# Moving one normalisation, one inverse deviation and half of a scaled difference in the first step of a fused transformer block

**Profile.** How to read it: one execution, slowest core, us unless ns; L and a number is a source line. 1 busy time by engine, 2 the same in 40 slices (tenths; PEclk the granted TensorE clock), 3 DMA queues, 4 the chain that set the end, 5 groups by cost and what they waited for, 6 DMA issues and landing times.

```text
span 681.4 us, 8796 instructions
## 1 busy us (share of the span) xinstructions
PE 644.9 (95%) x2808; PEld 424.4 (62%) x2808; DVE 518.4 (76%) x1644; ACT 299.7 (44%) x508; POOL 159.9 (23%) x202
## 2 busy tenths in 40 slices
PE   6668799999999999999999999999989997999997
PEld 4444566666666766666666767666656665667664
DVE  7889867988778877988779887988764877267554
ACT  4605635543465345543464344543455433442321
POOL 2445221521143021520143021520150203110000
PEclk9759779999999999999999999999989999899999
DMA  7210300000300030000300030000200011000100
GB/s 240 62 31 1 94 1 0 1 8 9 109 0 1 15 108 2 0 3 15 109 1 0 17 100 10 1 0 16 78 0 0 16 42 37 1 0 16 46 6 27
DMA packets 29647, 20.89 MB, mean 31 GB/s; under 512 B 2144, under 2 KB 27680, under 8 KB 29600
## 3 DMA queue, kind: packets, MB, share of 16 engines
q1 hardware_dynamic: 29600, 20.33, 9.6%
HBM read 11.93 MB, written 4.19 MB: 24 GB/s over the span
## 4 chain that ended last, share of the span: by engine, by line
PE 79%; DVE 10%; ACT 5%; issue 2%; POOL 1%; ACTq 0%; DVEq 0%; POOLq 0%
PE psCY L540 17%; PE psAB L329 11%; PE psAB L331 9%; PE psAB L330 9%; PE psR L467 7%; PE psCY L529 5%; PE psR L429 3%; PE psR L434 2%; PE psR L483 2%; PE psP L408 2%; PE psR L425 2%; PE psR L358 2%; DVE un L969 1%; PE psR L490 1%; PE psP L372 1%
## 5 line engine op out<-in xcount | busy, mean ns | idle before, releaser
L768 ACT ACTIVATE g<-psAB 128x512 f32<-128x512 f32 x128 | 76.4, 597 | 172.7 <-PE psAB L331 171.6
L540 PE MATMUL psCY<-hid,w 128*128 128x512 f32 (+1 forms) x288 | 148.9, 605 | 0.1
L1176 DVE TENSOR_TENSOR gu<-psAB,g 128x512 f32<-128x512 f32 x128 | 87.9, 687 | 71.3 <-ACT g L768 39.8
L329 PE MATMUL psAB<-h_h,w_h 128*128 128x512 f32 x256 | 131.3, 513 | 0.0
L331 PE MATMUL psAB<-h_l,w_h 128*128 128x512 f32 x256 | 102.1, 399 | 0.0
L330 PE MATMUL psAB<-h_h,w_l 128*128 128x512 f32 x256 | 101.7, 397 | 0.0
L1185 DVE TENSOR_TENSOR hid<-psCY,gu 128x512 f32<-128x512 f32 x128 | 88.0, 687 | 10.1 <-PE psCY L529 8.0
L329 PEld LDWEIGHTS psAB<-h_h,w_h 128*128 128x128 f32 x256 | 48.8, 190 | 31.6 <-issue 19.5
L467 PE MATMUL psR<-gf,f 128*128 128x512 f32 x128 | 64.0, 591 | 0.0
L731 ACT ACTIVATE gf<-psAB,f1bias 128x512 f32<-128x512 f32 x64 | 43.1, 686 | 42.6 <-PE psAB L331 30.7
L330 PEld LDWEIGHTS psAB<-h_h,w_l 128*128 128x128 f32 x256 | 49.0, 191 | 20.3 <-issue 14.1
(11 more groups left out here) (227 smaller groups left out, 1101.2 us busy)
## 6 DMA issues: line engine op xcount, KB each, us to landing
xa<-in_x SPq DMA_DIRECT2D x16, 256.0 KB, 4.1
xb<-in_x SPq DMA_DIRECT2D x16, 256.0 KB, 4.4
Xo<-X SPq DMA_DIRECT2D x8, 512.0 KB, 3.2
out<-o SPq DMA_DIRECT2D x16, 256.0 KB, 2.3
X<-in_w1T SPq DMA_DIRECT2D x1, 512.0 KB, 4.7
Xo<-in_w3T SPq DMA_DIRECT2D x1, 512.0 KB, 5.5
w<-in_w2T SPq DMA_DIRECT2D x1, 512.0 KB, 6.3
y<-in_sel SPq DMA_DIRECT2D x1, 512.0 KB, 5.3
```

What stands on the lines that cost most here:

```text
L329: pe.matmul(out, w_h, x_h, start=start, stop=False)
L540: pe.matmul(psY[:, :], w2[rows, uu, :], hid[rows, n % 3, :], start=(n % ALLU == 0), stop=(n % ALLU == ALLU - 1)).then_inc(w2_ps, 1)
L768: act.activation(g[:, n % 2, :], psA[:, :], ACT.Silu).then_inc(silu_done, 1)
L1176: dve.tensor_tensor(gu[:, n % 2, :], psB[:, :], g[:, n % 2, :], ALU.mult).then_inc(gu_ready, 1)
```

**Starting point.**

| | before |
|---|---|
| time, median of 3 runs | 681.45 us (679.61 to 683.44) |
| time of the profiled execution | 683.17 us |
| span of its profile | 681.4 us |
| TensorE (PE) busy | 644.9 us, 95% |
| VectorE (DVE) busy | 518.4 us, 76% |
| ScalarE (ACT) busy | 299.7 us, 44% |
| GpSimd (POOL) busy | 159.9 us, 23% |

**Computes.**

```python
h = _layernorm(x) * (1 + ca) + sa
# attention block on h
x_norm = _layer_norm(h, ln1_w, ln1_b)
Q = elu(_linear(x_norm, q_w, q_b)) + 1.0
K = elu(_linear(x_norm, k_w, k_b)) + 1.0
V = _linear(x_norm, v_w, v_b)
attn = _causal_linear_attn(Q, K, V)
h = h + _linear(attn, o_w, o_b)
g = gelu(_linear(_layer_norm(h, ln2_w, ln2_b), f1_w, f1_b))
x = x + ga * (h + _linear(g, f2_w, f2_b))
# mixture on the modulated norm of x
h = _layernorm(x) * (1 + cb) + sb
comb = ...            # top 4 of 16 experts, from the top 2 of 4 groups
y = einsum('tei,edi,te->td', silu(h @ w1) * (h @ w3), w2, comb)
x = x + gb * (y + shared_expert(h))
```

**Patch.** All of it acts in the first pass of the loop.

- `u1` of step 1 is computed by VectorE (`p_norm`, after the statistics of x of step 2), no longer by ScalarE in pairs of tiles between the gelus.
- On GpSimd, `inv_std("h", 1)` goes ahead of the four gated sums, and a wait for both halves of `u1` stands between them. The sums, `hb` and `inv_std("x", 2)` follow in the old order.
- `m_u` of step 2 is split: its first half stays in slot 6, its second goes to slot 9, ahead of `m_h(m, 1)`.

```diff
@@ ScalarE
-            def p_norm_tiles(p, first):
-
-                act.wait_ge(shift_done["h"], p + 1)
-                act.wait_ge(kT_ready, 2 * p)
-                act.wait_ge(qT_ready, 2 * p)
-                for k in (first, first + 1):
-                    last = act.activation(u1[:, k // TILES, k % TILES, :], h[:, k // TILES, k % TILES, :], ACT.Identity,
-                                          scale=rstd["h"][:, k:k + 1], bias=shift["h"][:, k:k + 1])
-                if first % TILES:
-                    last.then_inc(u1_ready, 1)
...
                         for i in range(2 * FC):
                             a_gelu(s, i)
-                            if c is None and i in (3, 4, 6, 7):
-                                p_norm_tiles(p, 2 * (3, 4, 6, 7).index(i))
@@ GpSimd
                             pool.wait_ge(s_wlo, len(SPLITS))
+                            inv_std("h", 1)
+                            pool.wait_ge(u1_ready, 4)
...
                         a_mix(s, 1)
                         if c is None:
-                            inv_std("h", 1)
                             p_hb(s, p, 0)
                             p_hb(s, p, 1)
                             inv_std("x", m)
@@ VectorE
-            def m_u(m):
+            def m_u(m, halves=(0, 1)):
 
                 dve.wait_ge(mv_done["x"], m + 1)
-                for q in range(2):
+                for q in halves:
...
+            def p_norm(p):
+
+                dve.wait_ge(rstd_done["h"], p + 1)
+                dve.wait_ge(qT_ready, 2 * p)
+                dve.wait_ge(kT_ready, 2 * p)
+                for q in range(2):
+                    normalise(u1, h, "h", q).then_inc(u1_ready, 1)
...
                         if m is not None:
                             for i in range(2 * FC):
                                 m_stats(m, i)
+                            if c is None:
+                                p_norm(p)
...
                     if c is None and n == MLP_SLOT:
-                        m_u(m)
+                        m_u(m, (0,))
...
                     if c is None and n == 9:
+                        m_u(m, (1,))
                         m_h(m, 1)
```

**Effect.** Change in run time: +0.62%.

The changed kernel takes 686.69 us (median of 8 runs, 685.86 to 687.20). The kernel before takes 682.32 us beside it (8 runs, 679.61 to 684.05). The ratio is 1.0062 with a 95% interval of 1.0042 to 1.0082, so the change costs about 4.2 us. The profiled execution took 686.01 us with a span of 684.2 us.

The account below looks back on a forecast made before the run. First pass bound by waits over MLP, X, its norm on VectorE and routing, not TensorE. Late gated sums put the power of x at 71.1 us, the norm of X 3.1 us later: 684.5 us, range 681.2 to 687.5 us.

Parts of the forecast that it names:

- a delay forecast 0.5 us too long: First pass, VectorE: the norm of X was forecast to start near 76.7 us, 3.1 us later than before.
- a term of 1.9 us that was put at nothing: From the norm of X to the routing: the prediction added no further delay, saying the routing has little slack.
- The gain: First pass: MLP ends one to three us sooner without ScalarE's 3.36 us wait; mean of h about 1.5 us forward.
- The chain to the norm of X: GpSimd's sums, hb and power of x (71.1 us), then VectorE's h and X: norm starts near 76.7 us, 3.1 us later.
- The four sums: GpSimd's gated sums, now behind u1: forecast at 1.3 us each, ending near 66.1 us.
- the power with two products ahead of it: GpSimd, behind hb (near 68.8 us): power of x, 1.75 us, with two products, forecast to end near 71.1 us.
- The moved half of u and the second half of h: VectorE: half of 2.16 us and 1.11 us, forecast to fit in the norm's 2.3 us wait for its power.
- The step that missed: Behind the norm of X: the routing has little slack to take up the 3.1 us delay.
- a way by which the time might be saved: TensorE, at granted clock 0.50 from 79 to 92 us, absorbs the delay or gets a better clock: 681 us.

**Why the prediction was right in direction and range, and short in size.**

The prediction was 684.5 us, between 681.2 and 687.5 us, with slower by over 0.5% as the likeliest of the three by little. Measured were 686.69 us against 682.32 us: a ratio of 1.0062 (1.0042 to 1.0082), a loss of 4.2 us where 3.1 us was forecast. The interval reaches below 0.5%, so that the loss is over 0.5% is likely and not certain. That the time fell into the range owes something to luck: a delay forecast 0.5 us too long stands against a term of 1.9 us that was put at nothing.

**The main cause.** GpSimd reaches four gated sums only after the power of h and the wait for u1, at 60.12 us and not at 48.79 us, when it had nothing else to do. What stands behind them, the sum of h and the output bias (hb) and the power of x of step 2, ends at 69.82 us and not at 65.17 us. VectorE needs that power for the first half of h of step 2, waits 2.83 us for it, and holds the second half of the sum X behind it. So the norm of X and the routing start late, while TensorE has nothing to do. With GpSimd's order of before and all else of the change kept, the kernel took 682.56 us, ratio 1.0008 (0.9990 to 1.0026), so the loss was gone. With that one half of h moved behind the second X, and GpSimd as late as in the changed kernel, it took 683.61 us, ratio 1.0008 (0.9988 to 1.0028). With GpSimd's order and wait put into the kernel before, where u1 comes from ScalarE and the wait lasts 6.25 us, it took 688.99 us, ratio 1.0100 (1.0069 to 1.0131). With the change whole but for GpSimd's wait for u1, it took 684.89 us, ratio 1.0039 (1.0018 to 1.0060), so the wait is at most a part of the loss (the interval overlaps with that of the change). But the order put alone into the kernel before cost nothing (682.16 us, ratio 0.9992, 0.9977 to 1.0007): the shares of order and wait do not simply add up.

**The gain: right, and worth nothing behind that wait.** The prediction held that the MLP would end sooner and that h of step 1 would no longer share time with the gated sums. The eight tiles of h took 2.18 us where they took 3.70 us, ScalarE's 3.36 us of waiting between the gelus were gone, and the last step of the MLP started 1.88 us sooner (65.77 us after, 68.33 us before, each counted from the start of u of step 1, at 44.00 and 44.68 us). But the second half of X waits for neither any more; it stands behind GpSimd's power and starts at 70.91 us. With GpSimd's order put back the norm of X started 0.64 us sooner than before, and even that showed no gain in time.

**The chain to the norm of X: right in its links, 0.5 us too long.** It was forecast 3.1 us later, and came 2.56 us later, counted from the start of u of step 1, a row that is the same in both. The four sums (5.25 us from 60.12 to 65.37 us), hb (2.56 us) and the power (1.65 us) took within 0.1 us what their rows before gave. The largest part of the 0.5 us is what the sum gave the power with two products ahead of it: 2.3 us, where they took 1.93 us (67.89 to 69.82 us). The moved half of u and the second half of h fitted into the wait for the power of X, as forecast. One link was not in the sum: the half of u that stayed ran beside the gated sums, and its four tiles took 4.89 us, where the four of the other half took 1.11 us. It cost nothing here, since it ended before the power of x did.

**The step that missed: what comes behind the norm of X.** The prediction carried the delay through to the routing unchanged, and named TensorE's granted clock only as a way by which the time might be saved. It went the other way. What was put at nothing was a term of 1.93 us. TensorE waited 6.18 us for the norm of X where it had waited 1.74 us, its granted clock fell from 1.00 to 0.50 (2.4 to 1.2 GHz) during that time, and the 16 small matmuls of the gate took 3.44 us, not 2.01 us. From the norm of X to the routing it is 7.09 us, not 5.16 us: 1.43 us of that in the gate, and 0.50 us in the transposes ahead of it. The delay of 2.56 us grew to 4.49 us, and the time grew by 4.2 us. By the Trainium skill (TensorE: Matmul & The Clock Gate, "What's actually happening") an idle TensorE drops to 1.2 GHz and gets 2.4 GHz back after sustained work. The trace agrees: the clock fell near 74.1 us, within the 6.18 us of waiting, and was at 1.00 again only near 98.0 us, after TensorE had been busy for 7.62 of 8.00 us. With 24 matmuls that nobody reads put into the gap the clock stayed at 1.00 through the gate, the gate took 2.09 us, the routing started 1.56 us sooner and the kernel took 684.70 us, ratio 1.0034 (1.0011 to 1.0057). The gate and the routing are shown by that; what it is worth in time is rough, as the interval overlaps with that of the change.

**What stays open.** A late routing is not always paid for. With only the power of h put ahead of the four sums in the kernel before, the routing started 2.83 us later and the time did not change (ratio 0.9992, 0.9977 to 1.0007). Its trace shows where most of the delay went: the next step's routing was only 0.97 us late (with the whole change 3.72 us), as TensorE's clock was at 1.00 from about 85.0 to 88.4 us and again from 95.3 us, and so for work that had run at 0.50 before. Over the seven kernels the loss in time follows the moment at which TensorE's clock is back at 1.00 for good, within about 1 us: it came 3.4 us later with the change (loss 4.2 us), 6.0 us later with order and wait put into the kernel before (6.8 us), 0.2 us sooner with the order alone (-0.5 us). In the three altered kernels that lost nothing the clock was at 0.50 for 17.1 us between 70 and 105 us, as in the kernel before; in the changed one for 23.9 us. But this is no rule: with the extra matmuls it was 13.7 us, and 2.3 us were lost all the same. Whether the moment of the rise sets the loss or only goes with it, and why it came as early as before in some kernels and 3.4 us later in the changed one, no run separates; each moment comes from a single profile.

**What to carry to other kernels.**

An engine that is idle for 4 us at one place may be doing its work early, in time that costs nothing. Before something is put ahead of such work, follow all that stands behind it in that engine's queue to the first instruction of another engine that waits for it, and see what that one holds up. Add what the delay makes the busiest engine do: here the gate's 16 small matmuls ran at full clock behind a wait of 1.74 us, and at half clock behind waits of 3.76 us and more, at 3.4 to 3.6 us in place of 2.0 us.

**What the runs showed of the hardware.**

Where VectorE and GpSimd overlap, VectorE is slowed and GpSimd hardly at all. The same eight tiles of norm (128x128, SBUF to SBUF) took 2.14 us on VectorE with GpSimd idle but for 0.30 us, 4.10 us partly beside hb and 8.21 us beside the gated sums; four tiles of u took 1.11 us apart from the sums and 4.89 us beside them, and eight of them 2.20 us and 8.47 us. GpSimd's own sum of 128x512 took 1.27 us with VectorE idle and at most 1.36 us beside it. A tile of u beside the sums thus took 1.22 us, nearly one whole GpSimd instruction. By the Trainium skill (SBUF — State Buffer, "Who interferes with whom") the two engines share a pair of ports under an exclusive lock, which one instruction holds to its end while the other engine is blocked. The trace agrees beside the sums, in that VectorE got about one tile through for each GpSimd instruction. It does not beside GpSimd's power of 128x8: four tiles of u ran inside it at their full pace, here in the kernel with the first half of h moved behind the second X, so a long GpSimd instruction does not always hold VectorE up:

```profile
71.35 1.74 POOL L849 TENSOR_TENSOR rstd_X<-ve_X,expo 128x8 f32<-128x8 f32 x1
71.51 1.13 DVE L977 SCALAR_TENSOR_TENSOR u<-xa,mv_x,modr 128x128 f32<-128x128 f32 x4
```

Nor does it slow every VectorE instruction: the sum X, which reads one of its inputs from PSUM, took 0.68 us beside hb and 0.68 us without it, and the statistics of X 0.87 us both times. The prediction's sum had no term for the half of u that stayed beside the sums.
